# Attention values with high and low halves side by side in one stationary operand

**Profile.** One profiled execution on the slowest core, in us unless ns is written; L12 is line 12 of the kernel. 1 busy time (PEld: TensorE's weight loads), 2 busy tenths in 40 slices (PEclk: granted clock), 3 DMA queues, 4 the chain that ended last, 5 costly groups with the idle time before them and its releaser, 6 DMA issues.

```text
span 483.0 us, 7426 instructions
## 1 busy us (share of the span) xinstructions
PE 463.1 (96%) x2456; PEld 390.6 (81%) x2456; DVE 344.5 (71%) x500; ACT 238.5 (49%) x388; POOL 274.9 (57%) x254
## 2 busy tenths in 40 slices
PE   8999999999999999999999999999999999999790
PEld 7877787888887888788887888788887888788680
DVE  4964788569764878559764878559774877668777
ACT  6563456632466236733466226732557226656360
POOL 2131075532768555882768555882668555948375
PEclk9999999999999999999999999999999999999896
DMA  8999043100031202210031202310031200100013
GB/s 292 323 300 219 0 109 83 71 0 2 17 116 43 67 0 63 113 45 0 11 119 43 65 0 54 120 43 0 10 122 45 43 1 0 67 22 1 1 59 116
DMA packets 36524, 33.92 MB, mean 70 GB/s; under 512 B 22544, under 2 KB 23056, under 8 KB 36496
## 3 DMA queue, kind: packets, MB, share of 16 engines
q1 hardware_dynamic: 36496, 33.57, 22.8%
HBM read 20.46 MB, written 12.58 MB: 68 GB/s over the span
## 4 chain that ended last, share of the span: by engine, by line
PE 75%; DVE 11%; ACT 5%; issue 4%; DMA 3%; SPq 2%; ACTq 0%; DVEq 0%
PE out_ps L362 25%; PE acc L362 24%; PE sc_ps L362 13%; PE pT_ps L490 3%; PE pT_ps L513 3%; PE acc L398 2%; DMA hf<-wvT 2%; DVE hf L952 2%; DVE pT_s L1017 2%; ACT pT_s L753 1%; PE acc L445 1%; PE acc L444 1%; DMA xf<-xT 1%; DVE s L1001 1%; SPq L275 1%
## 5 line engine op out<-in xcount | busy, mean ns | idle before, releaser
L362 PE MATMUL acc<-x_s,w_s 128*128 128x512 f32 x384 | 95.4, 397 | 0.9 <-ACT hf L722 0.9
L1239 POOL TENSOR_TENSOR s<-s,rden 128x1024 f32<-128x1024 f32 x28 | 58.6, 2094 | 62.0 <-DVE rden L1012 61.2
L362 PE MATMUL out_ps<-wo_s,act_s 128*128 128x512 f32 x360 | 91.8, 401 | 0.0
L362 PEld LDWEIGHTS acc<-x_s,w_s 128*128 128x128 f32 x384 | 70.5, 188 | 15.7 <-ACT hf L722 1.3
L362 PEld LDWEIGHTS out_ps<-wo_s,act_s 128*128 128x128 f32 x360 | 65.4, 188 | 13.6
L1243 POOL TENSOR_TENSOR r<-r,bcast 128x512 f32<-128x512 f32 x28 | 36.9, 1331 | 41.4 <-ACT r L763 41.4
L747 ACT ACTIVATE s<-s 128x1024 f32<-128x1024 f32 x28 | 29.7, 1062 | 47.9 <-DVE s L1001 47.9
L1266 POOL TENSOR_TENSOR r<-r,bcast 128x512 f32<-128x512 f32 x28 | 36.1, 1291 | 25.3 <-ACT r L767 25.3
L362 PEld LDWEIGHTS sc_ps<-k_bd,q_s 128*128 128x128 f32 x360 | 47.0, 190 | 3.3 <-DVE s L1001 0.8
L362 PE MATMUL sc_ps<-k_bd,q_s 128*128 128x256 f32 x360 | 48.1, 283 | 0.4 <-DVE s L1001 0.4
L362 PE MATMUL out_ps<-act_s,wq_s 128*128 128x512 f32 x192 | 47.7, 397 | 0.4 <-DVE act_s L956 0.4
(11 more groups left out here) (164 smaller groups left out, 791.9 us busy)
## 6 DMA issues: line engine op xcount, KB each, us to landing
xf<-xT SPq DMA_DIRECT2D x7, 1024.0 KB, 5.6
out<-r SPq DMA_DIRECT2D x28, 256.0 KB, 2.0
cw_b<-cw_scr SPq DMA_DIRECT2D x6, 256.0 KB, 3.7
hf<-w SPq DMA_DIRECT2D x4, 256.0 KB, 5.1
xf<-xT SPq DMA_DIRECT2D x4, 256.0 KB, 5.8
hf<-wkT SPq DMA_DIRECT2D x4, 256.0 KB, 6.1
r<-w SPq DMA_DIRECT2D x1, 1024.0 KB, 8.0
s<-wqT SPq DMA_DIRECT2D x1, 1024.0 KB, 10.9
```

Of the source, the lines that this page charges most:

```text
L362: mm = pe.matmul(out_ap, stat(a, k), mov(b, k), start=first and k == ks[0] and j == 0, stop=last and k == ks[-1] and j == 2)
L1239: pool.tensor_tensor(p, p, rden[:, t, :].unsqueeze(2).to_broadcast((P, HEADS, KEYS)), ALU.mult).then_inc(p_norm, PART)
```

**Timings so far.**

| | before |
|---|---|
| median of 3 runs | 484.28 us (484.09 to 485.11) |
| profiled execution, its own time | 484.78 us |
| its span in the trace | 483.0 us |
| PE busy | 463.1 us, 96% of the span, 2456 matmuls |
| DVE busy | 344.5 us, 71% |
| ACT busy | 238.5 us, 49% |
| POOL busy | 274.9 us, 57% |
| chain that ended last | PE 75%, DVE 11%, ACT 5% |
| mean granted TensorE clock | 0.988 |

**Computes.**

```python
# layer 0, x (4,1024,512), ctx_1024 (4,64,512)
scores = einsum('bsd,btd->bst', x, ctx_1024)
ti = einsum('bst,btd->bsd', softmax(scores), ctx_1024)
x = tanh(concatenate([x, ti], -1) @ trans_W + trans_b) + x
# layer 1, 16 heads of 32
Q, K, V = split_heads(x @ Wq.T + bq), split_heads(ctx_1024 @ Wk.T + bk), split_heads(ctx_1024 @ Wv.T + bv)
attn = softmax(einsum('bhqd,bhkd->bhqk', Q, K) / sqrt(32))
ctx = einsum('bhqk,bhkd->bhqd', attn, V)
x = x + ctx.transpose(0, 2, 1, 3).reshape(4, 1024, 512) @ Wo.T + bo
x = (x - mean(x)) * rsqrt(var(x) + 1e-5) * gamma + beta
```

**Patch.** In steps 0 to 5 the 128 columns of a pair's stationary operand hold the high values in the pair's own 64 columns and the low values in the other 64. Each pair is multiplied twice (with the high and with the low probabilities) into a bank of its own, eight bank uses in place of four. ScalarE copies the low-value half of each bank to the partitions of the other half (`value_part`), VectorE adds it to the own half with the bias (`attended_sum`), ScalarE makes the high part of the sum and VectorE the low part. The waits of PE's next products hang on these sums, and `attn_scores` of the next block's first tile moves ahead of `layer0_scores_T`. Step 6 and the tail keep the old form; `v_bd` is cleared and loaded in the old layout for them.

```diff
+        v_part = s[:, 1, :].rearrange("p (a n) -> p a n", a=2)
+        v_sum = [s[:, 0, 0:BLOCK], s[:, 0, BLOCK:], s[:, 2, BLOCK:], s[:, 0, 0:BLOCK]]
-        att_ps = [sc_ps[:, 0:BLOCK], sc_ps[:, BLOCK:2 * BLOCK], *acc]
+        pair_ps = [*out_ps, *sc_banks, *acc, *out_ps]
+        PAIR = PER_BLOCK // PAIRS
+        def pair_rows(p):
+            rows_of = [slice(a * 2 * HEAD_DIM, (a + 1) * 2 * HEAD_DIM) for a in range(2)]
+            return rows_of[p % 2], rows_of[1 - p % 2]
...
             def layer0_scores(st, d):
-                    pe.wait_ge(att_lo, st.at(0, 3 * PART))
+                    pe.wait_ge(att_sum, st.at(0, 5 * PAIR))
             def layer0_scores_T(st, d):
-                    pe.wait_ge(att_lo, st.at(0, PER_BLOCK))
+                    pe.wait_ge(att_sum, st.at(0, 6 * PAIR))
             def attn_scores(st, d, t):
+                    if d:
+                        pe.wait_ge(att_sum, st.at(0, 4 * PAIR))
+            def attend_pair(st, p):
+                if p == 0:
+                    pe.wait_ge(pT_lo, st.at(0, PER_BLOCK))
+                    pe.wait_ge(v_in, 16 * 8 * (st.batch(0) + 1))
+                    pe.wait_ge(q_lo, st.at(1, 2 * PART))
+                elif p in (4, 5):
+                    pe.wait_ge(q_lo, st.at(1, PART * (p - 1)))
+                elif p >= 6:
+                    pe.wait_ge(att_sum, st.at(0, PAIR * (p - 5)))
+                for l in (HI, LO):
+                    mm = pe.matmul(pair_ps[p], v_bd[:, 0, p // 2, p % 2, :], pT_s[:, l, p, :], start=l == HI, stop=l == LO)
+                mm.then_inc(av, PAIR)
...
-                for c in range(CHUNKS):
-                    attend(st, c)
+                for p in range(PAIRS):
+                    attend_pair(st, p)
                 residual_T(st, 0)
                 residual_T(st, 1)
                 layer0_scores(st, 2)
-                output(st, 0, ks[:2])
+                attn_scores(st, 1, 0)
                 layer0_scores_T(st, 2)
-                output(st, 0, ks[2:])
-                attn_scores(st, 1, 0)
+                output(st, 0)
...
+            def value_part(st, p):
+                act.wait_ge(av, st.at(0, PAIR * (p + 1)))
+                if p >= 4:
+                    act.wait_ge(att_sum, st.at(0, PAIR * (p - 3)))
+                own, other = pair_rows(p)
+                act.copy(v_part[own, p // 2 % 2, :], pair_ps[p][other, :]).then_inc(part_copied, PAIR)
+            def attended_hi_of_sum(st, c):
+                act.wait_ge(att_sum, st.at(0, 2 * PAIR * (c + 1)))
+                act.copy(act_s[:, HI, c, :], v_sum[c]).then_inc(att_hi, PART)
...
-                for c in range(CHUNKS):
-                    attended_hi(st, c)
+                for p in range(4):
+                    value_part(st, p)
+                attended_hi_of_sum(st, 0)
+                value_part(st, 4)
+                value_part(st, 5)
+                attended_hi_of_sum(st, 1)
+                value_part(st, 6)
+                value_part(st, 7)
+                attended_hi_of_sum(st, 2)
+                attended_hi_of_sum(st, 3)
                 residual(st, 0)
                 residual(st, 1)
                 scores0(st, 2)
...
+            def attended_sum(st, p):
+                own, _ = pair_rows(p)
+                c = p // 2
+                dve.wait_ge(part_copied, st.at(0, PAIR * (p + 1)))
+                if p == 6:
+                    dve.wait_ge(att_lo, st.at(0, PART))
+                dve.scalar_tensor_tensor(out=v_sum[c][own, :], in0=pair_ps[p][own, :], scalar=bias[own, 3, c:c + 1],
+                                         in1=v_part[own, c % 2, :], op0=ALU.add, op1=ALU.add).then_inc(att_sum, PAIR)
+            def attended_lo_of_sum(st, c):
+                dve.wait_ge(att_hi, st.at(0, PART * (c + 1)))
+                dve.tensor_tensor(act_s[:, LO, c, :], v_sum[c], act_s[:, HI, c, :].bitcast(F32),
+                                  ALU.subtract).then_inc(att_lo, PART)
...
                 for c in range(CHUNKS):
-                    attended_lo(st, c)
+                    attended_sum(st, 2 * c)
+                    attended_sum(st, 2 * c + 1)
+                    if c:
+                        attended_lo_of_sum(st, c - 1)
+                attended_lo_of_sum(st, CHUNKS - 1)
                 probs0(st, 2)
```

More of the change, by code:

```diff
@@ L211, in build @@
         root_step, consts_made = sem("root_step"), sem("consts_made")
+        part_copied, att_sum, v_cleared = sem("part_copied"), sem("att_sum"), sem("v_cleared")
+        PAIR = PER_BLOCK // PAIRS
         centred7_done = sem("centred7_done")
@@ L247, in load_v, with load_last_v @@
             def load_v(batch):
+                src = v_scr[batch, :, :, :].rearrange("p l (c n) -> p l c n", c=CHUNKS)
+                for a in range(2):
+                    for half in range(2):
+                        first = 2 * HEAD_DIM * a + HEAD_DIM * half
+                        for l in (HI, LO):
+                            col = 2 * HEAD_DIM * (a if l == HI else 1 - a) + HEAD_DIM * half
+                            sp.dma_start(v_bd[half * KEYS:(half + 1) * KEYS, 0, :, a, col:col + HEAD_DIM].bitcast(F32),
+                                         src[:, l, :, first:first + HEAD_DIM]).then_inc(v_in, 16)
+            def load_last_v():
+                batch = BATCHES - 1
                 for a in range(2):
@@ L339, in step @@
                 if new_batch_1:
-                    sp.wait_ge(av, st.at(0, PER_BLOCK))
-                    load_v(st.batch(1))
+                    if st.looped:
+                        sp.wait_ge(av, st.at(0, PER_BLOCK))
+                        load_v(st.batch(1))
+                    else:
+                        sp.wait_ge(v_cleared, 1)
+                        load_last_v()
             run_steps(sp, step)
@@ L495, in attend @@
                     pe.wait_ge(pT_lo, st.at(0, PER_BLOCK))
[L496 to L500, removed]
+                    pe.wait_ge(v_in, 16 * (8 * st.batch(0) + 4))
+                pe.wait_ge(q_lo, st.at(1, PART * (c + 1)))
+                banks = att6_ps
                 for a in range(2):
@@ L522, in output_bank_free @@
                 else:
-                    pe.wait_ge(q_lo, st.at(1, PART * (t + 1)))
+                    pe.wait_ge(att_sum, st.at(0, PAIR * (7 + t)))
                 if t == 0 and not st.has_prev:
@@ L603, in attend7 @@
                     pe.wait_ge(pT_lo, st.at(1, 2 * PART * (half + 1)))
-                    pe.wait_ge(v_in, 16 * 4 * (st.batch(1) + 1))
+                    pe.wait_ge(v_in, 16 * (8 * st.batch(1) + 4))
                     cols = slice(half * HALF, (half + 1) * HALF)
@@ L756, in attended_hi @@
                 act.wait_ge(av, st.at(0, PART * (c + 1)))
-                act.activation(act_s[:, HI, c, :], (att6_ps if st.last_but_one else att_ps)[c], ACT.Identity, bias=bias[:, 3, c:c + 1]).then_inc(att_hi, PART)
+                act.activation(act_s[:, HI, c, :], att6_ps[c], ACT.Identity, bias=bias[:, 3, c:c + 1]).then_inc(att_hi, PART)
+            def value_part(st, p):
[7 more added lines that the diff above has]
+                act.copy(act_s[:, HI, c, :], v_sum[c]).then_inc(att_hi, PART)
             def residual(st, t):
@@ L964, in attended_lo @@
                 dve.wait_ge(att_hi, st.at(0, PART * (c + 1)))
-                biased_lo(act_s[:, LO, c, :], (att6_ps if st.last_but_one else att_ps)[c], bias[:, 3, c:c + 1], act_s[:, HI, c, :]).then_inc(att_lo, PART)
+                biased_lo(act_s[:, LO, c, :], att6_ps[c], bias[:, 3, c:c + 1], act_s[:, HI, c, :]).then_inc(att_lo, PART)
+            def attended_sum(st, p):
[10 more added lines that the diff above has]
+                                  ALU.subtract).then_inc(att_lo, PART)
             def probs0(st, d):
@@ L1000, in tile_shift @@
                     dve.wait_ge(pT_done, st.at(d, PART))
+                if d and t == 0:
+                    dve.wait_ge(att_lo, st.at(0, PER_BLOCK))
                 dve.tensor_tensor(by_head(s[:, t % S_BUFS, :]), by_head(sc_ps[:, :]),
@@ L1297, in step @@
                     return
+                if not st.looped and st.odd:
+                    pool.wait_ge(av, st.at(0, PER_BLOCK))
+                    pool.memset(v_bd[:, 0, :, :, :].bitcast(F32), 0.0).then_inc(v_cleared, 1)
                 for t in range(TILES):
```

**Forecast.** TensorE was taken as the bound where the change acts. Per step, about 4 us of waits against 1.9 us saved lose 2.1 us net, about 13 us over six steps: 497 us, range 489.5 to 503.

**After the run.** New time over old: 1.0519, so slower.

The changed kernel takes 509.09 us (508.38 to 509.84, 4 runs) beside 484.18 us for the kernel before: a ratio of 1.0519 (95% interval 1.0495 to 1.0544), about 25 us slower. The forecast was 497 us, at most 503.

The account below looks back on a forecast made before the run.

Parts of the forecast that it names:

- the direction and the path: Slower by over 0.2% (chance 0.83): added VectorE and ScalarE work delays layer-0 scores, then their transposes, losing 2.1 us a step.
- the length of VectorE's chain: Per step, VectorE starts at about 148.75 and ends the eighth sum at about 155.8, each 512-column operation about 0.72 us.
- what the saved products are worth: Value products in six steps: 8 of 24 go, 0.24 us each, 1.9 us a step, 11.6 us if nothing waits.
- the favourable case: Operations on 64 partitions take about half as long, waits vanish, saving stays: about 474 us; faster by over 0.2% had chance 0.12.

**Why the prediction was wrong.**

**The main cause.** The change turns 4 VectorE operations of a step into 12 and 4 of ScalarE into 12, in front of work for which TensorE waits. In each of steps 1 to 5 the transposes of the layer-0 scores start 13.3 to 13.5 us after the first value product, where they started at 9.7 (in step 0, 12.6 against 9.6). A step without any fall of the clock took 58.47 us against 54.61. Six steps lose 25.07 us in the trace, all of the loss. With the third product (low values, high probabilities) left out of the kernel before, and none of the added operations, the time was 481.6 us beside 483.3: the loss comes with the added operations and the waits on them, not with the saved products. Behind the first wait lies a second limit of the same origin: VectorE's fuller queue moves its operations beside GpSimd's, which draws them out. With ScalarE's copy of the layer-0 scores moved ahead of the last high part and the residual tiles the kernel took 505.3 us; with GpSimd's scaling and shift of output tiles and its bias on the residual tiles cut to 8 of 512 columns, 501.5 us; with both, 491.2 us. The same cut of GpSimd's work in the kernel before left it at 483.6 us, so it is the change that made this work cost time.

**Right: the direction and the path.** The forecast said that the added operations outlast the saved products, that half the partitions cost as much as all, and that the time shows first at the layer-0 scores and then at their transposes, behind the last high part and two residual tiles. The trace has each of these: a 64-partition sum took 0.77 us, a 64-partition copy 0.59; ScalarE took 2.2 us from the last sum to the end of the scores copy, where 2.2 was forecast; TensorE waited 1.83 and 2.28 us in those two places. Putting back TensorE's old order left the kernel at 506.8 us, so the reordering is not the cause.

**Wrong: the length of VectorE's chain.** The step that failed took each of VectorE's ten operations up to the eighth sum at 0.72 us. By that size the eighth sum ends 9.7 us after the first value product (the forecast put 9.5, a slip of its sum) and the transposes start at 11.8. Measured were 11.1 and 13.3. Of VectorE's 1.4 us the eight sums at 0.77 us account for 0.4, the two low parts between them, 0.97 and 1.33 us, for 0.9, and the short gaps between operations for the rest. The low part was sized by an operation that reads PSUM; here it reads two SBUF operands, and beside a running GpSimd it took up to 1.33 us, beside an idle one 0.69 (step 0). With GpSimd's work cut in the changed kernel the low parts took 0.69 us in step 2 too, and the transposes started at 12.4 us. At 1.5 us in steps 1 to 5 and 0.7 in step 0 (12.58 - 11.84), this is about 8 of the 12 us between forecast and result.

**Missing: the clock.** The sum had no term for TensorE's clock. In steps 1 and 2 the granted clock fell to 0.50 (1.2 GHz) after the gap of 2.3 us in front of the transposes, and these steps took 59.9 and 60.0 us against 58.5 in step 3: about 3 us in all. In steps 4 and 5 the slow stretch fell into the layer-0 score products ahead of the second wait (2.67 and 3.06 us in place of 2.09) and that wait absorbed it.

**Wrong: what the saved products are worth.** The forecast took TensorE for the only bound, so that without waits 11.6 us would be saved and the time be near 474 us (484.3 - 11.6 is 472.7). With the third product left out and nothing added, the kernel took 481.6 us, ratio 0.9944. In step 1 TensorE was 1.8 us ahead after the value products, and 0.25 us ahead when the next block's projection started, because GpSimd's low parts of x (0.48 us of waiting) and VectorE's softmax, drawn out beside GpSimd, came next. So cheaper operations alone would not have given the favourable case.

**What the experiments corrected.** After the first comparison the gap in front of the transposes looked like the whole loss; moving ScalarE's copy of the scores ahead gave 4 us, not the 13 or more that were expected. Moving the low parts behind the sums started the transposes 2.1 us earlier and gave nothing (509.8 us). On the kernel with the early scores copy (505.3 us), cutting the eight sums to 8 of 512 columns gave 5 us (500.2); cutting ScalarE's eight copies likewise gave 1 us (504.0), which is not clear of the noise. Neither the sums nor the copies alone are the bound.

**Open.** With the early scores copy and GpSimd's work cut together, 1.07 us a step is left (55.68 against 54.61), while the transposes start at 10.6 us and not 9.7. This fits the sums that remain, but a kernel with the sums cut as well was not run. That the slow stretches of the clock come from TensorE's gaps is argued from where they lie and not shown: the same gap of 2.30 us in step 3 was followed by none.

**What to carry to other kernels.**

A TensorE with no gaps says what bounds the kernel now, not what its products are worth: leave the products out alone and see, or read how far behind the next engine's results come. Here 0.25 us of 1.9 was left in the step that was followed through. Before moving work to VectorE, count whole queues: what stands behind the new operations is shifted in time, and may fall on GpSimd's operations. Size an operation by a row with the same kinds of operands (PSUM or SBUF) and with the same neighbour running.

**What the runs showed of the hardware that was not expected.**

VectorE operations with two SBUF operands took far longer beside GpSimd: 0.42 became 1.46 and 1.49 us for 256 columns, 0.69 became up to 1.61 us for 512, and all came back to 0.42 and 0.69 when GpSimd's operations were cut to 8 columns. The long ones ended shortly after the GpSimd operation that ran beside them. In step 2 of the kernel with the early scores copy, VectorE's operation of 1.49 us ran from 223.61 to 225.10, beside this one of POOL, which ended at 224.81:

```profile
223.53 1.28 POOL L1323 TENSOR_TENSOR r<-r,bcast 128x512 f32<-128x512 f32 x1 [1.41 <-ACT r L814]
```

Some of GpSimd's own are drawn out too. The timeline of POOL in step 1 after:

```profile
153.65 1.28 POOL L1346 TENSOR_TENSOR r<-r,bcast 128x512 f32<-128x512 f32 x1
155.07 1.53 POOL L1348 TENSOR_TENSOR r<-r,bcast 128x512 f32<-128x512 f32 x1
156.57 1.29 POOL L1346 TENSOR_TENSOR r<-r,bcast 128x512 f32<-128x512 f32 x1
158.00 1.55 POOL L1348 TENSOR_TENSOR r<-r,bcast 128x512 f32<-128x512 f32 x1
```

The same operations (scaling and shift of an output tile) took 1.28 to 1.30 us in that step before; after, the two shifts took 1.53 and 1.55. The sums, with one operand in PSUM and one in SBUF, took 1.53 us for two in step 1, beside a busy GpSimd, and 1.53 us for two in step 0, beside an idle one, where the low part took 0.69:

```profile
96.97 0.69 DVE L1038 TENSOR_TENSOR act_s<-s,act_s 128x512 fp32r<-128x512 f32 x1
97.69 1.53 DVE L1033 SCALAR_TENSOR_TENSOR s<-acc,bias,s 64x512 f32<-64x512 f32 x2
```

The Trainium skill, "SBUF — State Buffer", section "Who interferes with whom", says that a VectorE instruction with two SBUF inputs contends with a GpSimd instruction that reads SBUF, because its second input comes through a read interface that the two share, and that one with at most one SBUF input, outside certain modes, does not. The traces agree on both sides: 0.42 to 1.49 us for one operation of the first kind, 1.53 us for two of the second, whatever GpSimd did. One cast with a single SBUF operand was drawn out as well, from 0.29 to 1.26 us beside GpSimd, in the kernel with the third product left out; no run here shows whether it ran in one of those modes.

Operations on half the partitions cost as much as on all: two copies of 64x512 took 1.19 us on ScalarE and two casts of 128x512 1.13 us; two sums of 64x512 took 1.53 us on VectorE, where two operations of 128x512, also with one operand in PSUM and one in SBUF, had taken 1.44 us.
